# Scores of causal attention: heads' stacked parts moved into two 64-row halves of TensorE's array

## What was changed

The tiles `qst` and `kst` hold half as many slots: two of a unit's four heads stand in rows 0 to 63 and the other two in rows 64 to 127, each with 48 rows of parts and, right under them, six rows for the maxima (three parts for two heads). The zero rows and the fills that wrote them are gone, and the query-side product takes 48 rows, the key-side one 54. `other_half` makes chunk i of the query side use the heads of the other half than chunk i of the key side; `tile_position` names the half. The last chunk of four heads is now two chunks of two, so a unit has 12 chunks. The loads come as one DMA for each half, with the same bytes in all.

```diff
@@ -37,8 +37,9 @@
 EPS = 1e-5
 PARTS = 6
 KS = PARTS * D
-MROW = 64
-KM = MROW + 3 * HU
+HALF = 64
+HZ = HU // 2
+KM = KS + 3 * HZ
 VC = 32
 NT = B * S // P + NE - 1
 ROW = 2 * E + 1
...
@@ -49,12 +50,23 @@
 EARLY = 8
-CHUNKS = [(3, h, 1) for h in range(4)] + [(2, h, 1) for h in range(4)] + [(1, 0, 2), (1, 2, 2), (0, 0, 4)]
+CHUNKS = ([(3, h, 1) for h in range(4)] + [(2, h, 1) for h in range(4)]
+          + [(1, 0, 2), (1, 2, 2), (0, 0, 2), (0, 2, 2)])
 NC = len(CHUNKS)
+
+
+def place_of(head):
+
+    g, i = divmod(head, HU)
+    return i // HZ, HZ * g + i % HZ
+
+
+def other_half(h0):
+    return (h0 + HZ) % HU
 PT_OFF = [0, HU * 512, HU * (512 + 384), HU * (512 + 384 + 256)]
 PT_LEN = HU * (512 + 384 + 256 + 128)
-LAST_CHUNK = [3, 7, 9, 10]
+LAST_CHUNK = [3, 7, 9, 11]
 def width(block):
...
@@ -145,8 +157,8 @@
             return ctx.enter_context(nc.psum_tensor(name, [P, 512], F32))
-        qst = sb("qst", [P, H, S], BF16)
-        kst = sb("kst", [P, H, S], BF16)
+        qst = sb("qst", [P, H // 2, S], BF16)
+        kst = sb("kst", [P, H // 2, S], BF16)
         pt = sb("pt", [P, 2, PT_LEN])
         wgu_sb = sb("wgu_sb", [P, NE, 2 * F])
         wdn_sb = sb("wdn_sb", [P, NE, 2, E])
...
@@ -335,8 +346,8 @@
                     sp.dma_start(rot_sb[:], rot_in).then_inc(rot_loaded, 16)
                     sp.dma_start(ident_mask[:], ident_mask_in).then_inc(mask_loaded, 16)
-            sp.wait_ge(zeros_done, 2)
-            sp.dma_start(kst[MROW:KM, :, :], sel_in).then_inc(sel_loaded, 16)
+            for z in range(2):
+                sp.dma_start(kst[HALF * z + KS:HALF * z + KM, :, :], sel_in).then_inc(sel_loaded, 16)
             def send_parts(n):
...
@@ -356,9 +367,11 @@
                 if n > 0:
                     sp.wait_ge(b_full, NC * (UB * (n - 1) + g + 1))
-                hs = slice(HU * g, HU * g + HU)
-                sp.dma_start(qst[0:KS, hs, :], q_scr.ap()[n % 2, :, hs, :]).then_inc(slot_loaded[g], 16)
-                sp.dma_start(kst[0:KS, hs, :], k_scr.ap()[n % 2, :, hs, :]).then_inc(slot_loaded[g], 16)
+                for z in range(2):
+                    rows_z, slots = slice(HALF * z, HALF * z + KS), slice(HZ * g, HZ * g + HZ)
+                    hs = slice(HU * g + HZ * z, HU * g + HZ * z + HZ)
+                    sp.dma_start(qst[rows_z, slots, :], q_scr.ap()[n % 2, :, hs, :]).then_inc(slot_loaded[g], 16)
+                    sp.dma_start(kst[rows_z, slots, :], k_scr.ap()[n % 2, :, hs, :]).then_inc(slot_loaded[g], 16)
             def load_maxima(u):
...
@@ -366,9 +379,11 @@
                 sp.wait_ge(p0_read, p0("mt", u) + 1)
                 if u >= UB:
                     sp.wait_ge(b_full, NC * (u - UB + 1))
-                sp.dma_start(qst[MROW:KM, HU * g:HU * g + HU, :],
-                             m12[:, :].rearrange("p (o s) -> p o s", o=1).broadcast_to([3 * HU, HU, S])
-                             ).then_inc(mrow_loaded[u % 2], 16)
+                for z in range(2):
+                    sp.dma_start(qst[HALF * z + KS:HALF * z + KM, HZ * g:HZ * g + HZ, :],
+                                 m12[3 * HZ * z:3 * HZ * (z + 1), :].rearrange("p (o s) -> p o s", o=1)
+                                 .broadcast_to([3 * HZ, HZ, S])
+                                 ).then_inc(mrow_loaded[u % 2], 16)
             send_parts(0)
             for g in range(UB):
...
@@ -427,16 +442,18 @@
             def a_chunk(u, i):
                 block_, h0, n = CHUNKS[i]
-                w, g, c = width(block_), u % UB, NC * u + i
+                w, g, c, h0 = width(block_), u % UB, NC * u + i, other_half(h0)
                 if i == 0:
-                    pe.wait_ge(slot_loaded[g], 32 * (u // UB + 1))
+                    pe.wait_ge(slot_loaded[g], 64 * (u // UB + 1))
                 if c >= len(a_ring):
                     pe.wait_ge(a_read, c - len(a_ring) + 1)
                 to = a_ring[c % len(a_ring)]
                 for j in range(n):
-                    h = HU * g + h0 + j
-                    pe.matmul(to[:, j * w:(j + 1) * w], qst[0:MROW, h, block_ * P:(block_ + 1) * P],
-                              kst[0:MROW, h, 0:w], start=(j == 0), stop=False, skip_group_check=True)
+                    z, slot_ = place_of(HU * g + h0 + j)
+                    rows_z = slice(HALF * z, HALF * z + KS)
+                    pe.matmul(to[:, j * w:(j + 1) * w], qst[rows_z, slot_, block_ * P:(block_ + 1) * P],
+                              kst[rows_z, slot_, 0:w], start=(j == 0), stop=False, skip_group_check=True,
+                              tile_position=(HALF * z, 0))
                 diag = to[:, 0:n * w].rearrange("p (j w) -> p j w", j=n)[:, :, w - P:w]
                 pe.matmul(diag, identb, mask[:, 0:n, :], start=False, stop=True,
                           skip_group_check=True).then_inc(a_full, 1)
...
@@ -446,16 +463,18 @@
                 block_, h0, n = CHUNKS[i]
                 w, g, c, kt = width(block_), u % UB, NC * u + i, 3 - block_
                 if i == 0:
-                    pe.wait_ge(mrow_loaded[u % 2], 16 * (u // 2 + 1))
+                    pe.wait_ge(mrow_loaded[u % 2], 32 * (u // 2 + 1))
                     if u < 1:
-                        pe.wait_ge(sel_loaded, 16)
+                        pe.wait_ge(sel_loaded, 32)
                 if c >= len(b_ring):
                     pe.wait_ge(b_read, c - len(b_ring) + 1)
                 to = b_ring[c % len(b_ring)]
                 for j in range(n):
-                    h = HU * g + h0 + j
-                    mm = pe.matmul(to[:, j * w:(j + 1) * w], kst[0:KM, h, kt * P:(kt + 1) * P],
-                                   qst[0:KM, h, kt * P:S], start=True, stop=True)
+                    z, slot_ = place_of(HU * g + h0 + j)
+                    rows_z = slice(HALF * z, HALF * z + KM)
+                    mm = pe.matmul(to[:, j * w:(j + 1) * w], kst[rows_z, slot_, kt * P:(kt + 1) * P],
+                                   qst[rows_z, slot_, kt * P:S], start=True, stop=True,
+                                   tile_position=(HALF * z, 0))
                 mm.then_inc(b_full, 1)
             def transposes(to, src):
...
@@ -861,7 +880,7 @@
             def reduce_chunk(u, i):
                 block_, h0, n = CHUNKS[i]
-                w, c = width(block_), NC * u + i
+                w, c, h0 = width(block_), NC * u + i, other_half(h0)
                 dve.wait_ge(a_full, c + 1)
                 nc.vector.tensor_reduce(mx[:, u % 2, block_, h0:h0 + n],
                                         a_ring[c % len(a_ring)][:, 0:n * w].rearrange("p (j w) -> p j w", j=n),
...
@@ -1320,10 +1340,6 @@
             root()
             pool.wait_ge(rstd_ready, 2)
-            nc.gpsimd.memset(kst[32:64, :, :].bitcast(I32), 0).then_inc(zeros_done, 1)
-            pool.wait_ge(zeros_done, 1)
-            nc.gpsimd.memset(qst[32:64, :, :].bitcast(I32), 0).then_inc(zeros_done, 1)
-            pool.wait_ge(zeros_done, 2)
             nc.gpsimd.iota(rows[:, :, 2 * E:ROW].bitcast(I32), [[P, T]], base=0, channel_multiplier=1).then_inc(ids_done, 1)
             nc.gpsimd.memset(zrow[:, 0:2 * E], 0.0).then_inc(zrow_done, 1)
             nc.gpsimd.memset(zrow[:, 2 * E:ROW].bitcast(I32), NOBODY).then_inc(zrow_done, 1)
```

More of the change, by code:

```diff
@@ L181, in block_kernel @@
         mres = sb("mres", [P, TB, HU])
-        mparts = sb("mparts", [P, TB, 3, HU], BF16)
+        mparts = sb("mparts", [P, TB, 2, 3, HZ], BF16)
         m12 = sb("m12", [3 * HU, S], BF16)
@@ L260, in block_kernel @@
         sel_loaded = sem("sel_loaded")
-        zeros_done = sem("zeros_done")
         vones_done = sem("vones_done")
@@ L501, in task @@
                         mm = pe.transpose(mt_view[:, t * P:(t + 1) * P],
-                                          mparts[:, t, :, :].rearrange("p c h -> p (c h)"), identb)
+                                          mparts[:, t, :, :, :].rearrange("p z c j -> p (z c j)"), identb)
                     mm.then_inc(p0_full, 1)
@@ L752, in task @@
                     if arg > 0:
-                        act.wait_ge(mrow_loaded[(arg - 1) % 2], 16 * ((arg - 1) // 2 + 1))
+                        act.wait_ge(mrow_loaded[(arg - 1) % 2], 32 * ((arg - 1) // 2 + 1))
                     nc.scalar.copy(m12[:, :], mt_view).then_inc(p0_read, 1)
@@ L872, in split_maxima @@
             def split_maxima(u, i):
-                m = mx[:, u % 2, :, :]
+                m = mx[:, u % 2, :, :].rearrange("p t (z j) -> p t z j", j=HZ)
+                res = mres[:, :, :].rearrange("p t (z j) -> p t z j", j=HZ)
                 if i > 0:
@@ L880, in split_maxima @@
                         dve.wait_ge(p0_full, p0("mt", u - 1) + 1)
-                    ins = nc.vector.tensor_scalar(mparts[:, :, 0, :], m, -1.0, None, ALU.mult)
+                    ins = nc.vector.tensor_scalar(mparts[:, :, :, 0, :], m, -1.0, None, ALU.mult)
                 elif i == 1:
-                    ins = nc.vector.scalar_tensor_tensor(out=mres[:, :, :], in0=m, scalar=-1.0,
```

(15 more changed lines are left out.)

## The program it belongs to

```python
x = L0_attn_x                                   # (4, 512, 128)
h = _layernorm(x)
q, k, v = (shape_heads(h @ W.T) for W in (Wq, Wk, Wv))     # (4, 16, 512, 8)
q = q * cos + rotate_half(q) * sin
k = k * cos + rotate_half(k) * sin
scores = jnp.einsum('bhqd,bhkd->bhqk', q, k) * 8 ** (-0.5)
scores = jnp.where(causal, -jnp.inf, scores)
out = jnp.einsum('bhqk,bhkd->bhqd', jax.nn.softmax(scores, axis=-1), v)
x = x + out.transpose(0, 2, 1, 3).reshape(B, S, E) @ Wo.T
x = x + _L0_ffn_ref(_layernorm(x), ...)         # sigmoid top-1 of 16 experts, plus a shared expert
```

## Where the time went without the edit

| what | value |
|---|---|
| median of three runs | 364.84 us (362.17, 374.0 and 364.84) |
| profiled execution, span from first to last instruction | 368.5 us |
| mean granted TensorE clock in it | 0.909 |
| PE busy | 334.7 us, 91% of the span |
| DVE (VectorE) busy | 225.2 us, 61% |
| ACT (ScalarE) busy | 156.6 us, 42% |
| POOL (GpSimd) busy | 143.8 us, 39% |

### One profiled run, no edit

How to read it: one execution, slowest core, us unless ns; L and a number is a source line. 1 busy time by engine, 2 the same in 40 slices (tenths; PEclk the granted TensorE clock), 3 DMA queues, 4 the chain that set the end, 5 groups by cost and what they waited for, 6 DMA issues and landing times.

```text
span 368.5 us, 6021 instructions
## 1 busy us (share of the span) xinstructions
PE 334.7 (91%) x1930; PEld 153.7 (42%) x1946; DVE 225.2 (61%) x604; ACT 156.6 (42%) x335; POOL 143.8 (39%) x171
## 2 busy tenths in 40 slices
PE   6488999999999999998999999999998785999992
PEld 2243323232333444433444333444336442666662
DVE  6973773453465677997666798686847740333341
ACT  1120033433343655554545565655664202555551
POOL 3718002011227346326436032242323770555554
PEclk9969865555599999999999999999999998999998
DMA  7158415531324178153266033101300224234320
GB/s 231 29 171 142 70 38 176 144 105 43 101 50 112 38 236 221 20 143 91 45 189 157 11 91 93 48 2 48 93 0 16 101 100 129 72 114 115 89 59 2
DMA packets 30101, 34.42 MB, mean 93 GB/s; under 512 B 3528, under 2 KB 25294, under 8 KB 30060
## 3 DMA queue, kind: packets, MB, share of 16 engines
q1 hardware_dynamic: 28312, 30.88, 31.5%
q0 software_dynamic: 1760, 3.16, 2.6%
HBM read 19.72 MB, written 14.51 MB: 93 GB/s over the span
## 4 chain that ended last, share of the span: by engine, by line
PE 71%; DVE 13%; DMA 5%; issue 3%; POOL 3%; ACT 2%; SPq 1%; POOLq 0%; DVEq 0%
PE ot L514 13%; PE b L457 11%; PE a L438 8%; PE a L660 8%; PE a L441 4%; DVE mx L866 4%; PE b L438 4%; PE p L463 4%; PE p L491 2%; PE b L441 2%; DVE xn L925 2%; PE b L669 2%; PE b L678 2%; PE ot L678 2%; PE p L501 2%
## 5 line engine op out<-in xcount | busy, mean ns | idle before, releaser
L725 ACT ACTIVATE pt<-b 128x512 f32<-128x512 f32 (+1 forms) x176 | 97.3, 561 | 115.1 <-PE b L457 113.7
L866 DVE TENSOR_REDUCE mx<-a 128x1 f32<-128x512 f32 (+3 forms) x118 | 74.5, 638 | 45.8 <-PE a L441 42.6
L1315 POOL TENSOR_SCALAR_AFFINE_SELECT pt<-pt 128x512 f32<-128x512 f32 x64 | 40.6, 638 | 142.6 <-ACT pt L725 142.3
L457 PE MATMUL b<-qst,kst 76*128 76x512 bf16 (+3 forms) x256 | 70.6, 330 | 0.0
L514 PE MATMUL ot<-pt,vaug 128*32 128x128 f32 (+3 forms) x512 | 52.8, 489 | 4.1 <-issue 1.7
L866 DVE TENSOR_REDUCE mx<-b 128x1 f32<-128x512 f32 (+3 forms) x58 | 37.0, 638 | 23.2 <-PE b L441 20.3
L438 PE MATMUL a<-kst,qst 64*128 64x512 bf16 (+3 forms) x172 | 47.6, 329 | 1.1 <-DMA kst<-k_scr 0.9
L457 PEld LDWEIGHTS b<-qst,kst 76*128 76x128 bf16 x256 | 24.5, 102 | 42.2 <-issue 20.2
L1382 POOL DMA_INDIRECT out<-pt x31 | 30.1, 970 | 30.6 <-DVE pt L1224 30.3
L1216 DVE TENSOR_TENSOR pt<-a,pt 128x256 f32<-128x256 f32 x31 | 13.2, 425 | 41.6 <-ACT pt L818 41.6
L660 PE MATMUL a<-wgu_sb,pt 128*128 x62 | 33.7, 627 | 0.0
(11 more groups left out here) (174 smaller groups left out, 472.7 us busy)
## 6 DMA issues: line engine op xcount, KB each, us to landing
wgu_sb<-in_w_gu SPq DMA_DIRECT2D x16, 256.0 KB, 3.5
pt<-rows_scr SPq DMA_DIRECT2D x31, 128.5 KB, 2.2
rows_scr<-zrow SPq DMA_DIRECT2D x7, 514.0 KB, 4.5
qst<-q_scr SPq DMA_DIRECT2D x16, 192.0 KB, 3.9
kst<-k_scr SPq DMA_DIRECT2D x16, 192.0 KB, 4.4
wdn_sb<-in_w_dn SPq DMA_DIRECT2D x16, 128.0 KB, 3.8
q_scr<-parts SPq DMA_DIRECT2D x4, 384.0 KB, 2.9
k_scr<-parts SPq DMA_DIRECT2D x4, 384.0 KB, 3.0
```

What stands on the lines that cost most here:

```text
L457: mm = pe.matmul(to[:, j * w:(j + 1) * w], kst[0:KM, h, kt * P:(kt + 1) * P], qst[0:KM, h, kt * P:S], start=True, stop=True)
L725: nc.scalar.activation(pt[:, u % 2, off:off + n * w], b_ring[c % len(b_ring)][:, 0:n * w], ACT.Exp, scale=SCALE).then_inc(b_read, 1)
L866: nc.vector.tensor_reduce(mx[:, u % 2, block_, h0:h0 + n], a_ring[c % len(a_ring)][:, 0:n * w].rearrange("p (j w) -> p j w", j=n), AX.X, A ...
L1315: nc.gpsimd.affine_select(out=v, in_=v, pattern=[[0, HU], [1, P]], compare_op=ALU.is_ge, fill=fill, base=0, channel_multiplier=-1).then_in ...
```

## Expected

The prediction took TensorE to set the pace where the change acts. Trios save 31 us, half clock another 4 us, less 13 us for VectorE and the added chunk: 22 us saved, so 343 us, range 326 to 370 us.

## On the chip

Change in run time: -4.1%.

The changed kernel takes 350.69 us (median of six runs, 347.88 to 358.73); the kernel before, measured beside it, 368.13 us (six runs, 362.17 to 374.0). The ratio is 0.9594 with a 95% interval of 0.9506 to 0.9682, so the kernel is 3.2 to 4.9% faster. Each ratio here compares, on both sides, only the fast executions (within 1.5% of the fastest of their kernel beside them), so it can differ from the ratio of the medians. The profile after is of the slowest execution (358.73 us, span 357.0 us at a mean clock of 0.882); the other five have spans of 346.1 to 349.1 us at 0.889 to 0.909.

A forecast was written before the change was run, and what follows sets the result against it.

The forecast's parts named there:

- The sign: Whole kernel: faster by over 2% at chance 0.70, within 2% at 0.14, slower at 0.16.
- the mechanism: Score products on TensorE: the two products of a trio stream at once in different halves of the array.
- 0.48 us for a trio: Query-side, key-side and mask product on TensorE at full clock: from 0.70 us to about 0.48 us, 0.22 us less.
- 35 us for the trios: Units' score products: 140 trios over 14 units save 31 us, and half clock another 4 us.
- 4 us more for half clock: About two units run at half clock, where each trio gives more: another 4 us saved.
- 13 us for VectorE and the added chunk: In the units: 13 us taken off the saving for busy VectorE and the added chunk in each unit.
- the zero fill at the start does not hold the first product: Start of the kernel: the zero fill does not delay the first product, so no gain was counted there.
- half clock throughout and 385 us: Rival: clock stays at 0.50 for all units, a unit some 17 us, kernel about 385 us; chance of slower 0.16.

## Review

### Why the prediction was right, and where it was not

The forecast was 343 us, a gain of 22 us with a range of 326 to 370 us. Measured were 350.7 us and a gain of 17.4 us by the medians, 15 us by the ratio of 0.9594. The sign and the mechanism were right; the total came close in part because two errors went against each other.

**The main cause** is the overlap of the two score products in the two halves of the array. At full clock a key-side product of 512 columns, its query-side partner and the mask product took 0.70 us, and take 0.48 us with the partners started at the same time (99.17 us for both in one pair). With the partners put back into the same half, and nothing else changed, the trio took 0.70 us again, and the kernel 373.8 to 415.9 us where the changed one takes 347.9 to 358.7 us. A part of that is half clock; at a like 75 to 81 us of it, it was 373.8 us against 350.8 and 350.9 us, and 373.5 and 373.7 us for the kernel before. The prediction's 0.48 us for a trio was right to the hundredth.

The Trainium skill, "TensorEngine Tiling (Array Packing)", section "Key Properties", says that tiles work independently and that a change of the tiling mode drains the engine. The trace agrees with both: the partners start together, and one product of 512 columns follows another after 0.22 us where both stand in 64-row tiles, but after 0.32 us where one spans 76 rows and the other 64.

**What VectorE takes back.** The prediction took 35 us for the trios (31 us at full clock, 4 us more for half clock) and took off 13 us for VectorE and the added chunk. With VectorE's maxima cut to 128 columns, seven units at full clock took 79.1 us, against 93.0 us without the overlap and with the whole maxima: 2.0 us saved a unit, close to the ten trios' 2.2. With the whole maxima the overlap saved about 1.1 us a unit. Over 14 units that is 28 us of trios, of which some 13 us are lost beside VectorE. The twelfth chunk and the rest of the new layout cost little: 93.0 us for seven units without the overlap, against 91.7 us in the kernel before, which is nearly 3 us over 14 units. So the term was of about the right size. Without the overlap, the smaller maxima shortened no unit that could be compared (the same 19.2 to 23.9 us in six units at half clock, 12.8 against about 12.9 us in one at full clock; the whole runs, 374.5 to 454.2 us, are too far apart to tell a few microseconds). So VectorE is a limit that chiefly the faster TensorE meets.

**The start was missed.** The step "the zero fill at the start does not hold the first product" failed. It looked at who waits for the fills by semaphore, and only one late load does. But VectorE's norm of the second sequence ran beside them: four instructions took 6.56 us with the fills and 1.11 us without, and again 6.56 us when the fills were put back on a spare tile. The first score product came 5.25 us earlier after the change (28.19 for 33.44 us). By the first key-side product 3.2 us of it were left where two kernels differ in the fills alone and had about the same clock up to there (44.7 for 47.9 us). In the whole kernel, putting the fills back gave 351.7 us, no difference that these runs can tell. So a term that the prediction put at nothing was worth 3 to 4 us.

The Trainium skill, "SBUF — State Buffer", section "SBUF: two separate sides", calls the port pair that VectorE and GpSimd share an exclusive lock, held for the whole instruction. The trace fits that: the fills end at 11.97 and 15.57 us, and two of the norm's four instructions end 0.15 us after the first, the other two 0.15 us after the second.

**The clock was mis-sized.** The prediction let the half clock stand at about two units, and made each trio there give more, 4 us in all. A trio at half clock does give more: it starts 1.16 us before the next product in the kernel before and 0.76 us in the kernel after.

```profile
84.76 0.61 PE L457 MATMUL b<-qst,kst 76*128 76x512 bf16 x1
...
85.92 0.63 PE L457 MATMUL b<-qst,kst 76*128 76x512 bf16 x1
```

```profile
73.51 0.60 PE L475 MATMUL b<-qst,kst 54*128 54x512 bf16 x1
...
74.27 0.50 PE L475 MATMUL b<-qst,kst 54*128 54x384 bf16 x1
```

But the time at half clock did not shrink with the work. In the two profiles it went, among the units, from 51.2 us in one stretch to 61.7 us in six (summed over windows of 1 us). That profile after is the slowest of its six executions, so it overstates the usual case; over all executions the changed kernel had 63 to 84 us, half of them over 71 us, and the kernel before 30 to 105 us in 18 executions, half of them over 67 us. So the clock gave nothing where 4 us stood. Added up, as an estimate: 28 us of trios where 31 us stood, nothing from the clock, some 15 us taken off for VectorE and the new layout where 13 us stood, and 3 us from the start where nothing stood, which is 16 us. The mis-sized trios and clock made the forecast too high, and the missed start hid a part of that.

The rival that the prediction named, half clock throughout and 385 us, did not come with the overlap. Without it much of that came: one profiled execution with both products in the same half had a clock of 0.79 and a span of 406.1 us, and one with light maxima besides 0.682 and 452.0 us. What brought it there is likely a part of the change that looked free. Cutting the query-side product of the kernel before from 64 rows to 48, the rest being zeros, raised its median from 369.2 to 393.9 us (5.0% by the two lowest executions of each). Four of the six executions had 125 to 223 us at half clock, where 18 executions of the kernel before had 30 to 105 us; the other two had 68 and 73 us. So the change seems to have two parts for the clock: fewer rows at work, which by themselves cost that kernel 18 to 25 us, and the overlap, which puts two products at work at once. Why fewer rows should do it no run shows. All ten timed runs with the overlap and the whole maxima lay between 347.9 and 358.7 us, and the twelve without it on the same layout (four of them with the smaller maxima) between 359.2 and 454.2 us. That the overlap also shields the clock is what these ranges suggest; no run changes the rows under the overlap, and it stays open how much of the gain hangs on it.

### What to carry to other kernels

Two products that need at most 64 rows each can stand in the two halves of the array and start together; put them next to each other in the order, and expect a product over the whole height to cost its drain on both sides, here 0.10 us each (0.32 us where it would be 0.22 ahead of the mask product, and 0.16 us for 0.06 behind it). Size what comes back from the engines that read the results by cutting their work in a trial run, as the overlap's worth nearly doubled here (1.1 to 2.0 us a unit) with VectorE out of the way. Do not trim rows of zeros from a product for their own sake: they cost no time, and without them this kernel sat at half clock about twice as long in the median of its executions (128 for 65 us). Compare executions at a like granted clock before you put a price on a change, and give the clock of each.

### What the runs showed of the hardware

The granted clock of TensorE can be at half (1.2 GHz) while the engine has no idle time to speak of: 50.06 of 51 us busy at 0.50 in the kernel before, 110.45 of 113 us busy at 0.50 with the query-side product on 48 rows, 282.80 of 282.80 us busy at 0.54 with both products in the same half and the smaller maxima. The busy share of the profile doesn't tell the level: at full clock there were 69.36 of 72 us busy with the query-side product on 48 rows. The Trainium skill, "TensorE: Matmul & The Clock Gate", section "What's actually happening", ties the level to how busy the engine has been of late; if busy is read as in the profile, these rows differ from it, and the rows decide.

Two GpSimd fills of 32 rows stretched four VectorE instructions on other tiles from 1.11 to 6.56 us. In the same execution the same four instructions for the first sequence, ahead of the fills, took 1.11 us:

```profile
7.16 1.11 DVE L925 TENSOR_SCALAR xn<-rows,mv,rstd 128x128 f32<-128x128 f32 x4
```

A microsecond at half clock cost only about 0.36 to 0.39 us of span here: 0.36 in three executions of three kernels from 36 to 171 us at half clock, 0.39 in eleven executions of the kernel before from 30 to 98 us. TensorE's own work does not double in it: a trio of the kernel before took 1.16 us at half clock and 0.70 us at full clock.
